# Casts moved from ScalarE to GpSimd, Silu from Tanh, and the last expert tiles two by two, in an attention and mixture-of-experts block

### Which function is being tuned?

```python
def attn(x):                                   # per sequence, 16 heads
    q, k, v = x @ Wq.T + bq, x @ Wk.T + bk, x @ Wv.T + bv
    q, k = rope(q), rope(k)
    attn = softmax(q @ k.T / sqrt(16))
    return (attn @ v) @ Wo.T + bo

def ffn(x):
    shared_out = (silu(xf @ sw1) * (xf @ sw3)) @ sw2          # hidden 512
    s = sigmoid(xf @ router_w.T)
    topk_idx = top_k(s + router_bias, 2)
    gates = s[topk_idx] / (sum of the two + 1e-9)
    routed_out = sum over the two experts e: gate_e * (gelu(xf @ ew1[e]) @ ew2[e])   # hidden 256
    return shared_out + routed_out

x = x + layernorm(attn(layernorm(x)))
x = x + layernorm(ffn(layernorm(x)))
```

### Which lines change?

- The orders of all five engines are new.
- The float16 casts `sh_h` (item SH) and `rot_h` (item RC) go from ScalarE to GpSimd, which also took and takes the difference to the low part. The cast `cT_l` (item XT1) goes from ScalarE to VectorE. For all but the last tiles `eh_h` is a GpSimd copy of `gel` instead of a second Gelu on ScalarE.
- Silu(z) of the shared expert was one Silu activation and one product. Now it is Tanh(z/2) on ScalarE and (tanh + 1) times z on VectorE; the halves sit in the factor of the second product.
- Frame 33 belongs to the tail now. In the tail all tiles of the last group run two by two (`in_pairs`), and the sums of the group before are put between the tiles (`between`). The last tiles take `eh_l` on VectorE and `eh_h` by a second Gelu as before.
- For the last tiles, buffers of attention that are no longer used serve as five row buffers and four weight buffers; loads are asked for three and four tiles ahead instead of two and three.

```diff
@@ -82,28 +82,27 @@
 
 ORDER = {
     "SP": (
-        "CL XR E0 REP1+1 XA1 MT0+1 E1 E2 E3 E4 E5 E6 E7 E8 LNC2 E9 LNF1 E10 DS1+1 REP0 E11 E12 MT1 LNF2 E13 "
-        "E14 E15 PF").split(),
+        "CL E0 E1 E2 REP0 E3 E4 XA1-1 E5 LNF1 MT1 E6 E7 LNC2 E8 E9 DS1+1 XR-1 REP1 E10 E11 MT0 PF LNF2 E12 "
+        "E13 E14 E15").split(),
     "PE": (
-        "C19+1 W8+1 C20+1 C21+1 XA0 XA1 A7+1 W9+1 A8+1 C22+1 W10+1 C23+1 A9+1 E0 A10+1 C24+1 OT1+1 W11+1 "
-        "A11+1 C25+1 Q0 C26+1 C27+1 S6+1 E1 A12+1 OT2+1 A13+1 W12+1 A14+1 C28+1 W13+1 A15+1 S7+1 C29+1 C30+1 "
-        "E2 E3 C31+1 A16 MT0+1 W14+1 A17 A18 W15+1 E4 OT3 A19 AT0 AT1 E5 A20 C0 WO0 A21 WO1 C1 E6 C2 E7 A22 "
-        "Q1 W0 A23 A24 E8 E9 C3 A25 DS0+1 Q2 A26 DS1+1 C4 C5 W1 A27 XT0 XT1 A28 C6 Q3 C7 C8 W2 RT W3 C9 E10 "
-        "E11 A29 A30 S0 S1 S2 A31 C10 V0 C11 W4 RK C12 MT1 C13 E12 W5 C14 E13 S3 A0 E14 C15 A1 S4 A2 A3 E15 "
-        "A4 W6 A5 OT0 C16 W7 A6 S5 C17 C18 V1").split(),
+        "A26 V1 A27 W2 C6 C7 XT0 E0 C8 A28 XT1 W3 XA0-1 C9 RT C10 E1 XA1-1 A29 S0 C11 E2 W4 A30 E3 RK C12 W5 "
+        "C13 E4 A31 E5 C14 W6 DS1+1 C15 MT1 E6 A0 A1 E7 A2 W7 A3 S1 A4 C16 E8 A5 Q0-1 A6 C17 S2 C18 A7 S3 C19 "
+        "E9 A8 A9 W8 C20 W9 A10 Q1-1 A11 C21 S4 C22 C23 W10 OT0 C24 E10 C25 E11 W11 A12 S5 A13 C26 S6 A14 W12 "
+        "OT1 C27 A15 S7 C28 A16-1 Q2-1 C29 W13 C30 C31 E12 W14 A17-1 MT0 W15 A18-1 A19-1 OT2 OT3-1 E13 E14 "
+        "A20-1 AT0-1 AT1-1 A21-1 E15 C0-1 WO0-1 A22-1 WO1-1 C1-1 Q3-1 C2-1 A23-1 W0-1 C3-1 DS0 C4-1 V0-1 C5-1 "
+        "A24-1 W1-1 A25-1").split(),
     "ACT": (
-        "G1+1 C17+1 C18+1 C19+1 C20+1 C21+1 RC3+1 XA0 C22+1 SH1+1 C23+1 XA1 SH2+1 C24+1 E0 C25+1 G2+1 C26+1 "
-        "C27+1 S6+1 E1 C28+1 C29+1 C30+1 C31+1 E2 E3 SH3+1 G3+1 E4 AT0 AT1 RC0 E5 C0 WO0 WO1 C1 E6 C2 E7 LNO2 "
-        "E8 E9 C3 DS0+1 LNC2 RC1 C4 DS1+1 C5 XT0 C6 XT1 C7 RC2 GX C8 C9 E10 G0 LNF2 E11 S0 S2 C10 C11 SH0 C12 "
-        "C13 E12 C14 E13 C15 E14 S4 E15 C16").split(),
+        "C3 LNO2 C4 C5 DS0+1 LNC2 C6 C7 XT0 C8 E0 XA0-1 C9 GX C10 G0 E1 S0 XA1-1 C11 E2 C12 E3 C13 E4 E5 C14 "
+        "C15 DS1+1 E6 E7 C16 E8 C17 C18 S2 G1 C19 E9 C20 C21 S4 C22 C23 C24 C25 E10 E11 G2 C26 S6 C27 C28 C29 "
+        "C30 C31 E12 G3 LNF2 E13 E14 AT0-1 AT1-1 E15 C0-1 WO0-1 WO1-1 C1-1 C2-1").split(),
     "POOL": (
-        "RC3+1 E0 GY0 SH1+1 GY1 SH2+1 GY2 E1 RA0 E2 GY3 SH3+1 E3 E4 E5 E6 LNO1 E7 LNO2 RA1 RC0 E8 LNC1 LNF1 "
-        "XL E9 RC1 RA2 RC2 E10 LNF2 RA3 CU E11 SH0 E12 LNA1-1 E13 SC0 SC1 E14 E15 SC2 SC3").split(),
+        "LNO1 LNO2 LNC1 LNA1-1 XL GY0 E0 GY1 E1 CU RA2 E2 GY2 E3 E4 E5 GY3 E6 RC2 E7 RA3 SC0 SC1 RC3 RA0-1 E8 "
+        "SH0 SH1 E9 E10 E11 SC2 RC0-1 SH2 LNF1 SC3 RA1-1 E12 SH3 E13 E14 LNF2 RC1-1 E15").split(),
     "DVE": (
-        "MC0+1 E0 S7+1 A16 MT0+1 A17 E1 A18 OT3 A19 AT0 AT1 A20 LNF1 A21 LNO1 A22 Q1 A23 A24 LNC1 LNA1-1 A25 "
-        "A26 Q2 A27 E2 A28 Q3 E3 RT GA GB GC A29 A30 GD A31 E4 S1 E5 E6 MC1 V0 POS E7 E8 MT1 TAB GK0 A0 S3 A1 "
-        "A2 A3 A4 A5 GK1 A6 E9 OT0 S5 LNA2-1 V1 A7 E10 E11 A8 XA0-1 E12 A9 A10 XA1-1 A11 E13 OT1 Q0-1 A12 A13 "
-        "A14 A15 OT2 E14 E15").split(),
+        "LNA1-1 E0 A22 LNO1 A23 Q3 E1 LNC1 A24 A25 A26 A27 V0 V1 LNA2-1 XT1 A28 RT XA0-1 GA GB GC E2 A29 "
+        "XA1-1 S0 A30 POS GD A31 MC1 TAB E3 MT1 E4 A0 A1 A2 A3 GK0 A4 S1 A5 A6 Q0-1 A7 A8 A9 S2 E5 E6 A10 S3 "
+        "GK1 A11 E7 Q1-1 S4 E8 OT0 LNF1 E9 A12 A13 S5 A14 S6 E10 A15 MC0 OT1 A16-1 E11 Q2-1 E12 E13 S7 A17-1 "
+        "MT0 A18-1 OT2 OT3-1 A19-1 E14 A20-1 AT0-1 AT1-1 A21-1 E15").split(),
 }
 
 SHIFT = {"a": 1, "b": 0, "c": -1}
@@ -143,6 +142,21 @@
     return text, 0
 
 
+def in_pairs(turned, upped, tiles):
+
+    out = [f"ED{t}" for t in upped]
+    turned, waiting = list(turned), list(tiles)
+    while turned or waiting:
+        now = turned + waiting[:2 - len(turned)]
+        out += [f"EX{t}" for t in now if t not in turned]
+        waiting = waiting[2 - len(turned):]
+        out += [f"EU{t}" for t in now]
+        turned, waiting = waiting[:2], waiting[2:]
+        out += [f"EX{t}" for t in turned]
+        out += [f"ED{t}" for t in now]
+    return out
+
+
 def tile_stream():
 
     tiles, sums = {}, {}
@@ -152,13 +166,23 @@
         tiles[at], sums[at] = [], []
         if at in (1, 2, 3):
             tiles[at] = [f"EW{e}" for e in range(4 * at - 4, min(4 * at, NE + 1))]
-        tail = at > LAST
+        tail = at > NB
         for g, hi in enumerate(HI):
             for n in range(LO[g], hi + 1):
                 if n == summed and last_down.get(g, at) < at and (tail or not sums[at]):
                     sums[at].append(n)
                     summed += 1
-        for _ in range(10 ** 6 if tail else SLOTS_LATE if at >= LATE_FROM else SLOTS_EARLY):
+        if tail:
+            if nxt < NTILES or turned or upped:
+                g = TILE_GROUP[(turned + upped + [nxt])[0]]
+                tiles[at] = in_pairs(turned, upped, range(nxt, T0[g] + NTL[g]))
+                for t in upped + [nxt]:
+                    last_down[min(g, TILE_GROUP[min(t, NTILES - 1)])] = at
+                last_down[g] = at
+                nxt, turned, upped = T0[g] + NTL[g], [], []
+            at += 1
+            continue
+        for _ in range(SLOTS_LATE if at >= LATE_FROM else SLOTS_EARLY):
             if upped:
                 t = upped.pop()
                 tiles[at].append(f"ED{t}")
@@ -195,6 +219,41 @@
 
 SEQS = [Seq(n) for n in range(NB)]
 TILES, SUMMED, END = tile_stream()
+LATE_TILES = min([number(t) for at in TILES if at > NB for t in TILES[at] if t[:2] == "EU"], default=NTILES)
+
+
+def slots_in_turn(early, late):
+
+    used, out = [0] * (early + late), []
+    for t in range(NTILES):
+        k = t % early if t < LATE_TILES else early + (t - LATE_TILES) % late
+        used[k] += 1
+        out.append((k, used[k]))
+    return out, [max((q for q in range(t) if out[q][0] == out[t][0]), default=None) for t in range(NTILES)]
+
+
+
+W_SLOT, W_BEFORE = slots_in_turn(3, 4)
+X_SLOT, X_BEFORE = slots_in_turn(4, 5)
+
+
+def sums_in_turn(sums):
+
+    out = []
+    for k, m in enumerate(sums):
+        for c in sums[(k + 1 if k else 0):k + 2]:
+            out += [f"{word}_{c}" for word in ("CL", "GY0", "GY1", "GY2", "GY3")]
+        out += [f"LNF1_{m}", f"LNF2_{m}"]
+    return out
+
+
+def between(tiles, others):
+
+    out = []
+    for k, t in enumerate(tiles):
+        out.append(t)
+        out += others[k * len(others) // len(tiles):(k + 1) * len(others) // len(tiles)]
+    return out if tiles else others
 
 
 def program(engine):
@@ -206,24 +265,18 @@
             frame = at - late
             n = frame + shift_of(word)
             if word[0] == "E":
-                k, tiles = int(word[1:]), TILES.get(frame, [])
+                k, tiles = int(word[1:]), TILES.get(frame, []) if frame <= NB else []
                 yield from (("item", t, frame) for t in tiles[k * len(tiles) // places:(k + 1) * len(tiles) // places])
             elif word.startswith(SUMS):
-                yield from (("item", f"{word}_{m}", frame) for m in SUMMED.get(frame, []))
+                yield from (("item", f"{word}_{m}", frame) for m in (SUMMED.get(frame, []) if frame <= NB else []))
             elif not 0 <= n < NB:
                 continue
             elif word[0] in "ACWG" and word[1:].isdigit():
                 yield word[0], int(word[1:]), SEQS[n]
             elif word not in ("TAB", "PF") or n in HI:
                 yield "item", word, SEQS[n]
-    for at in range(LAST + 1, END):
-        yield from (("item", t, at) for t in TILES[at])
-        sums = SUMMED[at]
-        for k, m in enumerate(sums):
-            for c in sums[(k + 1 if k else 0):k + 2]:
-                yield from (("item", f"{word}_{c}", at) for word in ("CL", "GY0", "GY1", "GY2", "GY3"))
-            for word in ("LNF1", "LNF2"):
-                yield "item", f"{word}_{m}", at
+    for at in range(NB + 1, END):
+        yield from (("item", t, at) for t in between(TILES[at], sums_in_turn(SUMMED[at])))
 
 
 PROGRAM = {engine: list(program(engine)) for engine in ORDER}
@@ -279,10 +332,10 @@
             continue
         ready = s.n if item == "PF" else s - AVAILABLE
         xs, ws = [], []
-        while asked_x < min(NTILES, seen_x + 2) and HI[TILE_GROUP[asked_x]] <= ready:
+        while asked_x < min(NTILES, seen_x + (3 if asked_x >= LATE_TILES else 2)) and HI[TILE_GROUP[asked_x]] <= ready:
             xs.append(asked_x)
             asked_x += 1
-        while asked_w < min(NTILES, seen_w + 3) and HI[TILE_GROUP[asked_w]] <= ready:
+        while asked_w < min(NTILES, seen_w + (4 if asked_w >= LATE_TILES else 3)) and HI[TILE_GROUP[asked_w]] <= ready:
             ws.append(asked_w)
             asked_w += 1
         after[s.n if item == "PF" else -1, item] = (xs, ws)
@@ -396,6 +449,19 @@
 
         psum = ctx.enter_context(nc.psum_tensor("psum", [P, 8 * L], F32))
 
+        def rows_at(t):
+            k = X_SLOT[t][0]
+            if k < 4:
+                return xt[:, k, :, :]
```

(118 more changed lines are left out.)

### Where does the old version spend its time?

One profiled execution on the slowest core, in us unless ns is written; L12 is line 12 of the kernel. 1 busy time (PEld: TensorE's weight loads), 2 busy tenths in 40 slices (PEclk: granted clock), 3 DMA queues, 4 the chain that ended last, 5 costly groups with the idle time before them and its releaser, 6 DMA issues. The chain is left out here.

```text
span 3695.7 us, 63303 instructions
## 1 busy us (share of the span) xinstructions
PE 2974.6 (80%) x21952; PEld 1450.9 (39%) x21952; DVE 2493.7 (67%) x5133; ACT 2741.9 (74%) x3640; POOL 1750.8 (47%) x1703
## 2 busy tenths in 40 slices
PE   3777889999999889988999989998999899857300
PEld 1223334444444444443444444444444344435200
DVE  6676887778788777877778867887787786420001
ACT  1455668999898878887889888897898798944200
POOL 3133334444455555554555455555555455442355
PEclk7888999999999999999999999999999999977755
DMA  3122224444455455555455455555555554445443
GB/s 96 41 78 83 68 90 112 122 118 122 137 144 147 110 155 139 139 134 153 127 146 143 134 151 141 132 129 146 141 149 134 153 132 132 138 135 169 121 102 85
DMA packets 232157, 464.80 MB, mean 126 GB/s; under 512 B 35488, under 2 KB 120352, under 8 KB 230816
## 3 DMA queue, kind: packets, MB, share of 16 engines
q1 hardware_dynamic: 182256, 390.85, 36.7%
q0 software_dynamic: 49152, 67.27, 9.1%
q10 hardware_dynamic: 432, 2.63, 0.2%
HBM read 270.42 MB, written 155.66 MB: 115 GB/s over the span
## 5 line engine op out<-in xcount | busy, mean ns | idle before, releaser
L1455 DVE TENSOR_REDUCE negm<-psum 128x2 f32<-128x1024 f32 x1024 | 1229.9, 1222 | 456.0 <-PE psum L704 438.3
L983 ACT ACTIVATE probs<-psum 128x1024 f32<-128x1024 f32 x1024 | 1026.4, 1023 | 268.6 <-PE psum L718 264.9
L731 PE MATMUL psum<-probs,vaug 128*32 128x512 f32 x4096 | 564.2, 621 | 0.1
L1127 POOL DMA_INDIRECT shd<-ys,places x256 | 399.1, 1559 | 304.4 <-DMA shd<-ys,places 120.9
L704 PE MATMUL psum<-kS,qS 48*128 48x512 f16 x2048 | 387.6, 395 | 80.8 <-DVE negm L1455 54.4
L718 PE MATMUL psum<-qS,kS 50*128 50x512 f16 x2048 | 375.8, 392 | 90.4 <-DVE negm L1455 72.3
L1085 POOL TENSOR_TENSOR eh_l<-gel,eh_h 128x512 f16<-128x512 f32 x184 | 223.8, 1216 | 423.8 <-ACT eh_h L965 423.8
L647 PE MATMUL psum<-wbuf,eh_h 128*128 128x256 f16 x1472 | 270.8, 286 | 110.4 <-POOL eh_l L1085 106.3
L1113 POOL DMA_INDIRECT xs<-xr,slots x256 | 252.8, 987 | 173.2 <-DVE xr L1418 101.5
L647 PE MATMUL psum<-xT,wbuf 128*128 128x256 f16 x2208 | 289.9, 284 | 14.3 <-ACT xT L957 14.3
L1081 POOL TENSOR_TENSOR sh_l<-hid,sh_h 128x512 f16<-128x512 f32 x128 | 179.7, 1404 | 227.7 <-ACT sh_h L926 227.7
(11 more groups left out here) (175 smaller groups left out, 6367.5 us busy)
## 6 DMA issues: line engine op xcount, KB each, us to landing
wbuf<-wexp SPq DMA_DIRECT2D x184, 512.0 KB, 4.2
xt<-xs SPq DMA_DIRECT2D x184, 257.0 KB, 3.1
ys<-yt SPq DMA_DIRECT2D x184, 256.0 KB
xs<-xs SPq DMA_DIRECT2D x64, 257.0 KB
xin<-x_dram SPq DMA_DIRECT2D x32, 512.0 KB, 4.3
qS<-rot_h SPq DMA_DIRECT2D x256, 64.0 KB, 3.2
kS<-rot_h SPq DMA_DIRECT2D x256, 64.0 KB, 3.4
x<-x_dram SPq DMA_DIRECT2D x32, 512.0 KB, 6.4
```

Source lines behind the costliest of these rows:

```text
L731: last = mm(pv[32 * j:32 * j + 32, :], vaug[:, s.n % 2, kt, 4 * g + j, :], probs[:, n % 2, j, :], start=(kt == 0), stop=(kt == 3))
L983: A(flat(probs[:, n % 2, 2 * p:2 * p + 2, :]), pair(("C", s.n, m)), ACT.Exp, scale=SM).then_inc(exp_done, 1)
L1127: nc.gpsimd.indirect_dma_start(out=shd[:, n % 2, t, :], out_offset=None, in_=ys[g], in_offset=bass.IndirectOffsetOnAxis(ap=places[:, n, k ...
L1455: V.tensor_reduce(negm[:, qt, :, j], pair(("A", seq, n)).rearrange("p (a b) -> p a b", b=L), axis=AX.X, op=ALU.max, negate=True).then_inc( ...
```

### How long did it take before?

| what | before |
|---|---|
| time, median of 3 (lowest to highest) | 3677.25 us (3670.48 to 3690.58) |
| profiled execution: time, span | 3697.47 us, 3695.7 us |
| mean granted TensorE clock, share of full | 0.921 |
| PE busy | 2974.6 us, 80% |
| DVE busy | 2493.7 us, 67% |
| ACT busy | 2741.9 us, 74% |
| POOL busy | 1750.8 us, 47% |
| ACT table loads for Exp, placed at line 983 | x167, 214.3 us |

### What did the forecast say?

The prediction took TensorE to bound the middle of the run without being full, and a chain through one tile at a time to bound the last tiles. Sum: 3677 - 90 - 115 = 3472 us, range 3390 to 3565.

### Faster or slower?

Change in run time: -7.3%.

| | before | after |
|---|---|---|
| median (lowest to highest) | 3674.02 us (3670.48 to 3690.58) | 3412.77 us (3399.31 to 3416.14) |
| profiled execution, span | 3695.7 us | 3411.4 us |
| mean granted TensorE clock | 0.921 | 0.943 |

The ratio is 0.927, 95% interval 0.924 to 0.930: 261 us less. The sum of the prediction was 3472 us, its range 3390 to 3565 us. The profiled execution of the kernel before took 3697.47 us, 23 us above the median, so differences between the two traces come out somewhat larger than those between the medians.

A forecast was written before the change was run, and what follows sets the result against it.

The forecast's parts named there:

- both terms of its sum: About 90 us saved in the middle of the run and about 115 us at its end, taken from 3677 us.
- the pipeline: Middle of the run, one period for each sequence: 3 us credited for each of 31 periods, about 90 us less.
- the tail: End of the run, last tiles and eight sums: 374 us falls to 258, about 115 us less.
- 3 us of the 10 us: Middle of the run: TensorE leaves about 10 us of each sequence unused, of which 3 us were credited as gain.
- ScalarE's relief by itself: Middle of the run: ScalarE loses some 9.4 us per sequence plus table loads, worth only what TensorE waited for.
- At most 2.9 Silu loads: ScalarE, per sequence: at most 2.9 Silu table loads of 1.28 us go, if Tanh shares Exp's table.
- The load on GpSimd: Middle of the run: GpSimd gets 10 to 16 us of moved work by estimate, staying under TensorE's load.
- The last four sums: End of the run: four of eight sums run between the tiles, leaving 4 x 27 = 108 us on GpSimd.
- A tile in a pair: Last tiles: about 5 us each in pairs, called TensorE's own work at that clock, instead of 6.86 us.
- this joint stage: Last 23 tiles with four sums between them: transfer-bound near 150 us instead of 110.
- The way to the other side: Slow GpSimd casts hinder VectorE's running maxima; every period grows 4.5 us, ending at 3700 us; chance of slower 0.03.

### Why was the prediction right, with both terms of its sum off?

The predicted direction and the range held (3412.8 us in 3390 to 3565, forecast 3472 us), but the two terms were mis-sized in opposite directions, the pipeline by 87 us too little and the tail by 31 us too much. That the sum came within 60 us is in part luck.

**The pipeline: forecast 90 us, measured about 177 us.** The prediction credited 3 us of the 10 us in each period in which TensorE did nothing. The period between ScalarE's casts `xr`, one for each sequence, fell from 98.55 to 92.11 us, by 6.4 us. TensorE went from 450.86 to 479.32 us busy in 500, so it stood 9.7 us of each period before and 3.8 us after. These 5.9 us are the term that was set at 3; the rest, about half a microsecond, is TensorE's own work, a little shorter at a granted clock of 0.99 instead of 0.97. By the traces 31 periods gave 196 us over the kernel with only the tail changed, and a tail longer by 22 us took part of it back.

**Its reason, that ScalarE's relief by itself brings part of TensorE's idle time back, did not hold for the casts.** With the orders of before, the new tail and only the casts moved, ScalarE was busy 1566 instead of 1725 us in 2000, and the kernel took 3611.1 us against 3588.3 us with the tail changed alone (ratios to the kernel before 0.981 and 0.977, with intervals that overlap). TensorE there waited for other things: for the low part of an expert tile on GpSimd, and once in four sequences for a Silu that stood behind a blocked GpSimd. In the new orders the same relief is worth a great deal: with only the casts back on ScalarE the kernel took 3664.1 us, and with only Silu back 3643.9 us, against 3412.8 us.

**The main cause of the pipeline's gain is that three parts work together: new orders, moved casts and Tanh for Silu.** With the new tail in all of them, the period was 98.4 us with all three old, 108.1 us with only the orders new, and 92.1 us with all three new; each combination of two that was run (new orders with moved casts 99.8 us, new orders with Tanh 100.6 us, moved casts with Tanh in old orders 102.5 us) was slower than the pipeline of before, and the one with only the casts moved was no faster (99.1 us). Tanh alone in the old orders wasn't run. The run with moved casts and Tanh in the old orders, and the two with the casts back on ScalarE in the new ones, rest on places that were chosen by hand: better places could lower them. Silu put back needed no choice of place, and neither did the casts moved in the old orders. But every run has one of two sets of orders, and the new set was laid out for Tanh and moved casts: what new orders laid out for Silu, or for casts on ScalarE, would take is open.

**What each part did is shown by TensorE's waits from 1000 to 3000 us.** With the tail changed alone it waited 40.0 us for low parts of expert tiles and 37.9 us for a jammed Silu. With the orders new as well, but casts and Silu as before, the first fell to 17.2 us and the second was gone, but waits for Exps stood in their place, 167.1 us (97.2 + 69.9). Either relief of ScalarE alone left many of these: 96.4 us with the casts moved and Silu kept, 73.9 us (62.1 + 11.8) with Tanh and the casts kept. With both reliefs 3.5 us were left. With Tanh and the casts kept on ScalarE, ScalarE also stood some 6 us of each period for the producers of its casts.

**How the orders and Tanh belong together is shown by the table loads.** In the old orders two of the four Silus of a sequence follow each other, and others stand beside a Gelu and share its change of table: ScalarE paid 13.5 loads of 1.28 us for each period, 3.5 of them because of Silu. The new orders put three of the four between Exps, where Silu pays a load and so does the Exp behind it. With Silu this costs 16.9 loads, with Tanh 10.0. The difference is 8.8 us of ScalarE's time, and putting Silu back made the period 7.65 us longer, although ScalarE was busy only 82% of the time: the loads lie between an Exp and the next one. The Trainium skill, "ScalarE: Activation LUTs", section "Table sets: the hidden batching unit", lists exp and tanh in one set and gelu in another. The trace agrees: in the kernel after, loads stand only at Exp (x109) and Gelu (x109), and none at Tanh. For the load itself the page's section "What ACT_TABLE_LOAD costs" gives about 1283 ns, which is what every profile here shows.

**"At most 2.9 Silu loads" was too low a bound.** The prediction counted only the loads that stood at Silu. Some Exps behind a Silu paid one as well, so 3.5 loads of each period went (13.5 to 10.0).

**The load on GpSimd was estimated a little too high.** Put at 10 to 16 us for each sequence, its casts took four times 0.61, four times 0.77 and 5.7 times 0.65 us, 9.2 us in all, and GpSimd stayed at 66% busy (328.81 of 500 us).

**The tail: forecast 115 us, measured 84 us by the times (77 us between the two traces from the last xr cast; 99 us, 445.5 to 346.5, where the orders stayed those of before).** The last four sums came as forecast: four of eight run between the tiles, and for the sums left GpSimd took about 111 us (3300 to 3411), where 108 were said. A tile in a pair was to take 5 us, called TensorE's own work; but 44.70 us busy in 80 are only 3.8 us for each tile of 6.86 us, and with sums between them the tiles took 6.3 us each (low parts from 3148.8 to 3287.1 us, 22 steps). All 23 with their sums took 147 us (3144 to 3291), near the 150 that were said for this joint stage. That transfers bound it isn't shown: the DMA share rose to 0.74 to 0.75, but TensorE waited only 20.5 us there for weights to arrive. What the prediction missed is a stall. From the timeline of the kernel after (start, duration, idle time and its releaser at the end of a line):

```profile
3105.76 1.06 PE L889 MATMUL psum<-ident,qS 128*128 128x128 f16 x16
...
3119.30 1.61 POOL L1192 DMA_INDIRECT shd<-ys,places  x1 [17.69 <-DMA shd<-shs]
...
3141.85 2.07 ACT L957 ACTIVATE shd<-shd,shift,rstd 128x256 f32<-128x256 f32 x4 [35.05 <-POOL shift L1108]
3143.83 1.91 ACT L1012 ACTIVATE xT<-psum 128x1024 f16<-128x1024 f16 x2
...
3144.93 3.35 PE L717 MATMUL psum<-xT,probs 128*128 128x256 f16 x15 [38.12 <-ACT xT L1012]
```

One more sum, the last of the group before the last two, is in the orders ahead of the last tiles. In ScalarE's order the copy of the turned rows of the first tile stands behind its part of that sum, for which it waits 35.05 us until GpSimd has gathered it, and TensorE stands 38.12 us. Tiles and stall took 185 us (3106 to 3291) where 150 were forecast. With this sum put among the others the tail fell by 17 us in the traces and the time from 3412.8 to 3401.8 us, a difference that the intervals don't separate (ratios 0.927 and 0.924): the other sums, too, make ScalarE wait between the tiles. The new orders also lengthened the tail, for with the orders of before it took 346.5 us where the kernel after has 368.4. By the traces 15 of these 22 us lie between the last cast `xr` and the first low part of the last tiles (90.5 and 105.8 us), and 7 in the tiles (131.5 and 138.3 us).

**The way to the other side existed, but not for the reason given.** The prediction's way to a slower time was that GpSimd's casts slow VectorE's maxima. These took 1222 ns before and 1221 ns after. What did make the pipeline slower was a mismatch of orders and work: 3898.9 us with only the orders and the tail new.

### What carries over to other kernels?

On engines that work in order, the order and the placing of work are one choice: the new orders alone made this pipeline slower (108.1 us for 98.4), the moved casts alone gave nothing (99.1 us), and with Tanh both gave 92.1 us. So a part that loses alone isn't refuted, and the room that a busy share shows on an engine is usable only where the orders let the limiting engine gain from it. Count table loads by the neighbours of each activation, not by the activation: Tanh between Exps cost none here, Silu two. When a tail is rearranged, look at what stands in each engine's order in front of its first item.

### What was not expected of the hardware?

A GpSimd subtraction of 128x512 for `sh_l`, unchanged itself, took 1404 ns on average over the page of before, and 1489 ns from 1000 to 3000 us; in the kernel after it took 1157 ns in that window. The mean of before mixes two kinds: from 1500 to 1920 us each one took either 1.16 us or 1.73 to 1.76 us, while all 86 of the kernel after took 1.15 to 1.16 us. It stands behind a cast of its own engine now instead of one of ScalarE. No run here separates this from the work that runs beside it. The casts of one shape on GpSimd took 612 ns (`sh_h`), 646 ns (`eh_h`) and 766 ns (`rot_h`), also unexplained.
